# Starts of a graph kernel's edge windows by counting products instead of row fetches, a new order of its loads, and its check column set once

## The diff under test

It has three parts. The row fetches and the counting in the rows go: one product sums differences of every 25th edge's destination (32 heads in a row of 800) over the rows below each start, and the place is counted among these heads, so that a window begins at a head up to 24 edges ahead of the place. All 14 window fetches are issued back to back. The loads of x move to SyncE's queue behind the packed edges, and those of the weights wait until the edges are packed; the first norm's statistics stand ahead of the decoding, its normalising between the decoding of the two halves of the windows, its ReLU goes to ScalarE, and the weight norms move behind the keys. In the build the constant column of `ohh` is written once ahead of the loop, column NB by an operation of its own, and the check column is read twice in 14 groups instead of once in each.

```diff
+HS = 25
+HN = EC // HS
...
-        hcol = sb("hcol", [ER, 1], F32)
-        hdiag = sb("hdiag", [ER, ER], F32)
+        heads = sb("heads", [ER, HN], F32)
+        steps = sb("steps", [ER, HN + 1], F16)
+        before = sb("before", [ER, ER], F32)
...
-        below = T[0:WP, 2 * NP:2 * NP + WG * ER]
-        junk = T[0:WP, 3 * NP:3 * NP + EC]
+        starts = T[0:ER, 2 * NP:2 * NP + NW].bitcast(I32)
+        starts16, below = (T[0:ER, NP:2 * NP].bitcast(F16)[:, i * NW:(i + 1) * NW] for i in range(2))
+        less = T[0:WP, 3 * NP:3 * NP + WG * (HN + 1)].rearrange("p (g n) -> p g n", n=HN + 1)
...
-        check = [z[:, NB * GD:HC * GD] for z in stage]
+        checks = [z.rearrange("p (z c d) -> p z c d", z=HG, d=GD)[:, :, NB, :] for z in stages]
...
             sp.dma_start(packed[0:E].rearrange("(r c) -> r c", c=EC), e_dst).then_inc(S("packed_out"), 16)
             sp.dma_start(packed[E:E + CAP].rearrange("(o c) -> o c", o=1), pad_i[:, :]).then_inc(S("packed_out"), 16)
+            sp.wait_ge(S("x_pad"), 1)
+            sp.dma_start(x_nm[:, 0:NB - 1, :], a["x"][0:(NB - 1) * P, :].rearrange("(b p) d -> p b d", p=P)).then_inc(S("x_in"), 16)
+            sp.dma_start(x_nm[0:NLAST, NB - 1, :], a["x"][(NB - 1) * P:N, :]).then_inc(S("x_in"), 16)
...
+            g.memset(before[:, :], 0.0).then_inc(S("before"), 1)
+            pool.wait_ge(S("before"), 1)
+            g.affine_select(out=before[:, :], in_=ident[0:ER, 0:ER], compare_op=ALU.not_equal, fill=-1.0, base=1,
+                            pattern=[[-1, ER]], channel_multiplier=1).then_inc(S("before"), 1)
+            g.iota(starts, [[WD, NW]], base=0, channel_multiplier=0).then_inc(S("starts"), 1)
...
-            def row_of(w):
-
-                pool.indirect_dma_start(out=rows_i[w % 4], out_offset=None, in_=a["dst"].rearrange("(r c) -> r c", c=EC),
-                                        in_offset=bass.IndirectOffsetOnAxis(ap=small_i[0:WP, 0, w:w + 1], axis=0)
-                                        ).then_inc(S(f"row_in{w % 4}"), 16)
-
-            pool.wait_ge(S("rowidx"), 1)
-            for w in range(4):
-                row_of(w)
+            pool.wait_ge(S("startidx"), 1)
+            pool.wait_ge(S("packed_out"), 32)
             for w in range(WG):
-                pool.wait_ge(S("startidx"), w + 1)
-                if w == 0:
-                    pool.wait_ge(S("packed_out"), 32)
                 pool.indirect_dma_start(out=wa[0][:, w * CAP:(w + 1) * CAP].bitcast(I32), out_offset=None,
                                         in_=packed.rearrange("(e o) -> e o", o=1),
                                         in_offset=bass.IndirectOffsetOnAxis(ap=small_i[0:WP, 1, w:w + 1], axis=0)
                                         ).then_inc(S(f"windows_in{int(w >= WHALVES[0][1])}"), 16)
-                if w + 4 < WG:
-                    row_of(w + 4)
...
             pe.wait_ge(S("heads"), 1)
-            pe.wait_ge(S("ones"), 1)
-            mm(ps[:, 0, 0:ER], ones[0:ER, :], hdiag[:, :], start=True, stop=True).then_inc(S("heads_mm"), 1)
+            pe.wait_ge(S("before"), 2)
+            mm(ps[0:ER, 0, 0:HN], before[:, :], heads[:, :], start=True, stop=True).then_inc(S("heads_mm"), 1)
+            pe.wait_ge(S("below"), 2)
+            for g in range(WG):
+                t = mm(ps[0:WP, 3, g * (HN + 1):(g + 1) * (HN + 1)], below[:, g * WP:(g + 1) * WP], steps[:, :], start=True, stop=True)
+            t.then_inc(S("below_mm"), 1)
...
-            pe.wait_ge(S("norms"), 1)
-            mm(ps[:, 1, 0:4], ones[:, :], bound[:, 0:4], start=True, stop=True).then_inc(S("norms_mm"), 1)
...
                 t.then_inc(S("keys_t"), 1)
+            pe.wait_ge(S("norms"), 1)
+            mm(ps[:, 1, 0:4], ones[:, :], bound[:, 0:4], start=True, stop=True).then_inc(S("norms_mm"), 1)
             pe.wait_ge(S("keys"), len(KEY_QUADS))
+            pe.wait_ge(S("bounds"), 1)
...
-            act.dma_start(x_nm[:, 0:NB - 1, :], a["x"][0:(NB - 1) * P, :].rearrange("(b p) d -> p b d", p=P)).then_inc(S("x_in"), 16)
+            act.wait_ge(S("edges_in"), 32)
+            act.wait_ge(S("pack_ready"), 1)
...
-            act.wait_ge(S("x_pad"), 1)
-            act.dma_start(x_nm[0:NLAST, NB - 1, :], a["x"][(NB - 1) * P:N, :]).then_inc(S("x_in"), 16)
...
+            def copy_keys(half):
+
...
+                for q, (h, kq, g0) in enumerate(KEY_QUADS):
+                    if h != half:
...
+                    act.wait_ge(S("keys_t"), q + 1)
+                    to = keys[:, kq, g0 * WP:(g0 + n) * WP, :] if kq < KU else kw[:, g0 * WP:(g0 + n) * WP, kq - KU, :]
+                    A(to, ps[:, 5 + q % 2, 0:n * WP].unsqueeze(2).broadcast_to([P, n * WP, 2]), ACT.Copy).then_inc(S("keys"), 1)
...
+                for h, (lo, hi) in enumerate(HALVES if name == "l0" else ()):
+                    act.wait_ge(S("ln_ln"), h + 1)
+                    t = A(op[:, lo:min(hi, HB), 0, :], hn[:, lo:min(hi, HB), :], ACT.Relu)
+                    if hi > HB:
+                        t = A(op[0:HP, HB, 0, :], hn[0:HP, HB, :], ACT.Relu)
+                    t.then_inc(S("ln_high"), 1)
...
-            layernorm("l0", after_roots=weight_norms)
-            for q, (half, kq, g0) in enumerate(KEY_QUADS):
-                n = min(4, WG - g0)
-                act.wait_ge(S("keys_t"), q + 1)
-                to = keys[:, kq, g0 * WP:(g0 + n) * WP, :] if kq < KU else kw[:, g0 * WP:(g0 + n) * WP, kq - KU, :]
-                A(to, ps[:, 5 + q % 2, 0:n * WP].unsqueeze(2).broadcast_to([P, n * WP, 2]), ACT.Copy).then_inc(S("keys"), 1)
+            layernorm("l0", after_roots=lambda: copy_keys(0))
+            copy_keys(1)
+            weight_norms()
...
+            link(v.memset(steps[:, HN:HN + 1], 1.0))
+            dve.wait_ge(S("starts"), 1)
+            link(v.tensor_copy(starts16, starts))
             dve.wait_ge(S("dst_in"), 16)
-            link(v.tensor_copy(hcol[:, :], e_dst[:, 0:1]))
-            v.tensor_scalar(hdiag[:, :], ident[0:ER, 0:ER], hcol[:, :], None, ALU.mult).then_inc(S("heads"), 1)
+            v.tensor_copy(heads[:, :], e_dst.rearrange("p (n s) -> p n s", s=HS)[:, :, 0]).then_inc(S("heads"), 1)
+            dve.wait_ge(S("heads"), 1)
+            v.tensor_scalar(below, starts16, heads[:, 0:1], None, ALU.is_gt).then_inc(S("below"), 1)
             dve.wait_ge(S("heads_mm"), 1)
-            below3 = below.rearrange("p (g r) -> p g r", r=ER)
-            link(v.tensor_tensor(below3, ps[0:WP, 0, 0:ER].unsqueeze(1).broadcast_to([WP, WG, ER]),
-                                 wbase[:, :].unsqueeze(2).broadcast_to([WP, WG, ER]), ALU.is_lt))
-            link(v.tensor_reduce(small[0:WP, 0, :], below3, AX.X, ALU.add))
-            link(v.tensor_scalar(small[0:WP, 1, :], small[0:WP, 0, :], -1.0, 0.0, ALU.add, ALU.max))
-            v.tensor_copy(small_i[0:WP, 0, :], small[0:WP, 1, :]).then_inc(S("rowidx"), 1)
+            v.tensor_copy(steps[:, 0:HN], ps[0:ER, 0, 0:HN]).then_inc(S("below"), 1)
+            dve.wait_ge(S("below_mm"), 1)
+            counted = ps[0:WP, 3, 0:WG * (HN + 1)].rearrange("p (g n) -> p g n", n=HN + 1)
+            v.tensor_scalar(small[0:WP, 0, :], counted[:, :, HN], -1.0, 0.0, ALU.add, ALU.max)
+            v.tensor_scalar(small[0:WP, 1, :], counted[:, :, HN], 1.0, float(HS), ALU.min, ALU.mult)
+            link(v.tensor_tensor(less[:, :, 0:HN], counted[:, :, 0:HN], wbase[:, :].unsqueeze(2).broadcast_to([WP, WG, HN]), ALU.is_lt))
+            link(v.tensor_reduce(small[0:WP, 2, :], less[:, :, 0:HN], AX.X, ALU.add))
+            link(v.tensor_scalar(small[0:WP, 2, :], small[0:WP, 2, :], -1.0, 0.0, ALU.add, ALU.max))
+            link(v.tensor_tensor(small[0:WP, 2, :], small[0:WP, 2, :], small[0:WP, 1, :], ALU.mult))
+            v.scalar_tensor_tensor(out=small_i[0:WP, 1, :], in0=small[0:WP, 0, :], scalar=float(EC), in1=small[0:WP, 2, :],
+                                   op0=ALU.mult, op1=ALU.add).then_inc(S("startidx"), 1)
...
-                if w == 5:
+                if w == 0:
...
-                if w == 8:
+                if w == 1:
                     dve.wait_ge(S("mw"), 1)
-                    norm_of = scratch[:, 0:5 * D].rearrange("p (w d) -> p w d", d=D)
+                    norm_of = tmpf[:, 11 * CH - 5 * D:11 * CH].rearrange("p (w d) -> p w d", d=D)
...
-            def first_norm(w):
-
-                if w == 0:
-                    dve.wait_ge(S("x_in"), 32)
-                if w < 9:
-                    statistics(3 * w, min(3 * w + 3, NB))
-                if w == 9:
-                    for lo, hi in HALVES:
-                        variance(lo, hi)
-                if w in (10, 11):
-                    lo, hi = HALVES[w - 10]
-                    dve.wait_ge(S("ln_std"), w - 9)
-                    link(v.reciprocal(st[:, 3, lo:hi], st[:, 2, lo:hi]))
-                    normalise(lo, hi).then_inc(S("ln_ln"), 1)
-
-            for w in range(WG):
-                dve.wait_ge(S(f"row_in{w % 4}"), 16 * (w // 4 + 1))
```

(65 more changed lines are left out.)

## What the kernel has to compute

```python
def _layernorm(x, axis=-1, eps=1e-05):
    m = jnp.mean(x, axis=axis, keepdims=True)
    v = jnp.var(x, axis=axis, keepdims=True)
    return (x - m) / jnp.sqrt(v + eps)
...
    def _sage_conv(x, edge_index, W_l, b_l, W_r):        # twice in _L0_gnn_ref
        src, dst = (edge_index[0], edge_index[1])
        agg = _seg_mean(x[src], dst, x.shape[0])
        return agg @ W_l + b_l + x @ W_r
...
        for _ in range(STEPS):                           # _L1_gnn_ref, STEPS = 3
            t = jnp.einsum('nd,kod->kno', h, W_et) + b_et[:, None, :]
            msg = t[etypes, src]
            a = jax.ops.segment_sum(msg, dst, num_segments=n_nodes)
            h = _gru_cell(a, h, W_ih, b_ih, W_hh, b_hh)
        gate = jax.nn.sigmoid(jnp.concatenate([h, features], axis=1) @ i_w.T + i_b)
        return gate * (h @ j_w.T + j_b)
...
    edge_index = jnp.stack([src, dst])
    deg = jnp.maximum(jax.ops.segment_sum(jnp.ones(dst.shape, jnp.float32), dst, num_segments=3125), 1.0)
    h = jnp.maximum(_layernorm(x, axis=-1), 0.0)
    x = x + _L0_gnn_ref(h, edge_index, L0_gnn_W_l1, L0_gnn_b_l1, L0_gnn_W_r1, L0_gnn_W_l2, L0_gnn_b_l2, L0_gnn_W_r2)
    h = jnp.maximum(_layernorm(x, axis=-1), 0.0)
    x = x + _L1_gnn_ref(h, src, dst, edge_type_4, ...)
    h = jnp.maximum(_layernorm(x, axis=-1), 0.0)
    x = x + _L2_gnn_ref(h, edge_index, L2_gnn_W1, L2_gnn_b1, L2_gnn_W2, L2_gnn_b2)
    h = jnp.maximum(_layernorm(x, axis=-1), 0.0)
    x = x + _L3_gnn_ref(h, L3_gnn_W, L3_gnn_b, deg, deg, src, dst)
    return x
```

## Baseline

| | before |
| --- | --- |
| median of 3 runs | 1735.75 us (1735.03 to 1735.85) |
| the profiled execution, its own time | 1732.56 us |
| its span in the profile | 1730.7 us |
| granted TensorE clock, mean | 0.972 of full speed |
| PE (TensorE matmul) busy | 1581.9 us (91%) |
| PEld (weight load) busy | 945.5 us (55%) |
| DVE (VectorE) busy | 605.8 us (35%) |
| ACT (ScalarE) busy | 361.0 us (21%) |
| POOL (GpSimd) busy | 32.9 us (2%) |
| build groups, 98 of them: L1227 DVE (`ohp`) | 119.4 us, 1219 ns each |
| the same: L1235 DVE (`oho`) | 100.5 us, 1025 ns each |
| the same: L1225 DVE (`ohh`) | 36.1 us, 368 ns each |
| the same: L1218 and L1230 DVE | 8.7 and 8.1 us, 166 ns each; 7.1 us, 72 ns each |
| the same: L526 PE (16 products in a group) | 164.3 us, 273 ns each |

### Its profile

How to read it: one execution, slowest core, us unless ns; L and a number is a source line. 1 busy time by engine, 2 the same in 40 slices (tenths; PEclk the granted TensorE clock), 3 DMA queues, 4 the chain that set the end, 5 groups by cost and what they waited for, 6 DMA issues and landing times.

```text
span 1730.7 us, 25264 instructions
## 1 busy us (share of the span) xinstructions
PE 1581.9 (91%) x9203; PEld 945.5 (55%) x9203; DVE 605.8 (35%) x1272; ACT 361.0 (21%) x537; POOL 32.9 (2%) x40
## 2 busy tenths in 40 slices
PE   1369999989899999999999999999999999799897
PEld 0258888885555555554555555455555557455444
DVE  3899999974592000001000000200000004315332
ACT  0366666650021111111000000100000001101000
POOL 2400000000010000000000000000000000000000
PEclk9679999999999999999999999999999999899999
DMA  6335555544423333332333333233333320133332
GB/s 159 87 86 144 147 149 152 144 138 154 190 101 133 123 119 125 130 133 101 133 133 133 133 133 133 101 133 123 120 125 130 133 100 1 67 127 139 133 107 96
DMA packets 131984, 213.86 MB, mean 124 GB/s; under 512 B 59139, under 2 KB 115194, under 8 KB 117582
## 3 DMA queue, kind: packets, MB, share of 16 engines
q1 hardware_dynamic: 124848, 203.93, 34.6%
q0 software_dynamic: 1568, 5.82, 1.2%
q10 hardware_dynamic: 5502, 3.19, 0.8%
HBM read 170.77 MB, written 42.14 MB: 123 GB/s over the span
## 4 chain that ended last, share of the span: by engine, by line
PE 79%; DVE 10%; issue 7%; ACTq 2%; DVEq 1%; ACT 0%; DMA 0%
PE ps L631 60%; PE ps L741 4%; PE ps L526 3%; DVE ring L1225 1%; PE ps L498 1%; DVE ring L1235 1%; ACTq L814 1%; DVE hr L1076 1%; PE ps L751 1%; PE ps L747 1%; PE ps L750 1%; PE ps L746 1%; PE ps L749 1%; PE ps L745 1%; DVE bst L1053 1%
## 5 line engine op out<-in xcount | busy, mean ns | idle before, releaser
L631 PE MATMUL ps<-ring,op 128*128 128x448 fp8e4 x5488 | 1051.4, 354 | 16.5 <-DVE op L1085 14.6
L631 PEld LDWEIGHTS ps<-ring,op 128*128 128x128 f16 x5488 | 538.8, 98 | 527.2 <-issue 19.9
L1470 DVE TENSOR_TENSOR tmp<-ps,T 128x448 f32<-128x448 f32 x21 | 13.1, 625 | 743.9 <-PE ps L741 743.9
L526 PE MATMUL ps<-ring 128*128 128x104 f16 x1568 | 164.3, 273 | 27.0 <-DVE ring L1235 23.5
L526 PEld LDWEIGHTS ps<-ring 128*128 128x128 f16 x1568 | 142.4, 114 | 45.1 <-DVE ring L1235 36.7
L983 ACT ACTIVATE tmp<-ps 128x448 f32<-128x448 f32 x84 | 45.5, 541 | 538.7 <-PE ps L631 538.7
L1227 DVE TENSOR_TENSOR ring<-iota,tmp 128x2048 f16<-128x2048 f16 x98 | 119.4, 1219 | 8.8 <-PE ps L526 8.8
L1235 DVE TENSOR_TENSOR ring<-ring,T 128x1664 f16<-128x1664 f16 x98 | 100.5, 1025 | 13.6 <-DVE ring L1230 1.9
L917 ACT ACTIVATE ring<-ps 128x832 uint16<-128x832 f32 x98 | 79.6, 864 | 37.8 <-PE ps L526 36.8
L917 ACT ACTIVATE hr<-ps 128x832 uint16<-128x832 f32 x98 | 79.7, 864 | 36.7 <-PE ps L526 36.3
L987 ACT ACTIVATE tmp<-ps,brz 128x448 f32<-128x448 f32 x21 | 13.3, 634 | 271.5 <-PE ps L749 271.5
(11 more groups left out here) (242 smaller groups left out, 1002.0 us busy)
## 6 DMA issues: line engine op xcount, KB each, us to landing
ring<-adjacency SPq DMA_DIRECT2D x112, 1400.0 KB, 6.0
adjacency<-ring SPq DMA_DIRECT2D x49, 384.0 KB, 2.7
adjacency<-hr SPq DMA_DIRECT2D x49, 384.0 KB, 2.7
adjacency<-ring SPq DMA_DIRECT2D x98, 8.0 KB, 2.3
adjacency<-hr SPq DMA_DIRECT2D x98, 8.0 KB, 2.3
out<-x_nm SPq DMA_DIRECT2D x1, 1536.0 KB
T<-in_dst SPq DMA_DIRECT2D x1, 390.6 KB
T<-in_src SPq DMA_DIRECT2D x1, 390.6 KB
```

What stands on the lines that cost most here:

```text
L526: t = mm(ps[:, q * 2 + w % QW // 4, at:at + OC].rearrange("p (k c two) -> p k c two", k=KM, two=2), ohp[:, s, w, :], oho[:, s, w, :, :, :] ...
L631: t = mm(ps[:, bank, 0:CH].rearrange("p (g d) -> p g d", d=GD), op[:, b, r, :], ring8[:, slot, b], start=(b == 0 and r == 0), stop=(b == H ...
```

## Expected

Preparation and build were taken to lie wholly on the path, VectorE pacing the build, the rest TensorE's and unchanged. 1735.75 - 16 (build) - 15 (preparation) = 1704 us, range 1692 to 1715.

## Measured

Run time went down by 2.2%.

| | before | after |
| --- | --- | --- |
| median of 4 runs each | 1735.39 us (1734.90 to 1735.85) | 1697.90 us (1696.32 to 1700.05) |
| ratio, 95% interval | | 0.9784 (0.9770 to 0.9798) |
| the profiled execution, its own time | 1732.56 us | 1700.05 us |
| its span | 1730.7 us | 1697.7 us |
| first `ohh` instruction of the build | 100.14 us | 85.79 us |

The kernel is 37.5 us faster by the medians. The two traces differ by 33.0 us, because the profiled execution of before ran 2.8 us under its median and that of after 2.2 us above. In the traces the build starts 14.35 us sooner, lasts 256.06 us instead of 275.65 us (19.6 us less), and what follows is 1.0 us longer. The build of before ended at 375.79 us, not at about 369 us as said above; no step of the argument uses that figure.

A forecast was written before the change was run, and what follows sets the result against it.

The forecast's parts named there:

- about 369 us: Time up to which the build was said to run in the kernel before the change.
- The term of the build: Build, paced by VectorE: forecast 16 us shorter, with part of the gain taken back at TensorE.
- About 2.49 us remain: One VectorE group of the build: 2.68 us less 0.30 and 0.02, plus about 0.09 and 0.05 us.
- a column of 14 groups at 36.8 us: Build: a column was put at 36.8 us against 39.2 us, including TensorE's extra products.
- The stretch of 0.30 us: Build, each group: the check and the rewritten constant with the wait on it take 0.30 us, which goes.
- The build then starts near 85 us, 15 us sooner: Preparation: without row fetches and packed store ahead of the windows, it ends near 85 us instead of 100.14 us.
- The first window fetch: Preparation: window fetches start near 23 us instead of 35.10 us, all 14 issued by 41 us.
- The path named as the last one: Preparation's end: key copies start near 60 us after the weight products; 24 pairs take 20 us, with the ReLU between halves.
- the codes: Preparation: decoded windows, forecast ready at about 67 us.
- the low parts: Preparation: VectorE's last operations on the normalised features, forecast at 77 us, before the keys end.
- Slower if the weight loads ... delay the weight products: Preparation: held-back weight loads, issued over 33 us, delay products and keys; build starts near 120 us, 1745 us; slower 0.02.
- The price of 1745 us: Whole kernel: time forecast if the build starts near 120 us and TensorE keeps its pace.

## Looking back

### Why the prediction was right, and where its terms were off

The prediction was 1704 us, with 16 us gained in the build and 15 us in the first stage. Measured were 1697.9 us. The direction and both places held. The term of the build was too small, and in the first stage a wait was missed that hardly touched the sum. (The exact sum of the terms, 1735.75 - 16 - 15, is 1704.75 us.)

**The main cause.** The gain has two parts that add. The new build alone, put into the kernel before, took 1716.1 us against 1735.4 us; the new first stage alone, with the old build, took 1715.5 us. In the build it is one small operation with the wait on it: the constant column of `ohh` was rewritten in each of the 98 groups by a memset of 0.07 us, and `oho`, the next large operation, waited for it. With this rewriting put back, and `ohh` compared in one operation again, the changed kernel took 1716.5 us, 18.6 us more, and its groups 2.68 us instead of 2.42 us: as long as before the change. No run kept the memset without the wait, so the two were not told apart by a run; in the trace of this one the start of `oho` lies 0.30 us further behind that of `ohp` than in the changed kernel (1.44 against 1.14 us), and half of that, 0.15 us, is idle time of VectorE that ends with the memset. In the first stage VectorE had 18.8 us less work, above all the 14 counts in fetched rows (14.6 us in 14 operations of 1.04 us), and 4.4 us more idle time. The decoding of the windows, for which VectorE had first to be through with the counts, began at 40.6 us instead of 73.7 us.

**"About 2.49 us remain" of a group, a column of 14 groups at 36.8 us, the build 16 us shorter: right in kind, too small.** A plain group takes 2.42 us. With the two wide checks, which each add 0.29 us to a group of their own, the mean over 14 groups is 2.46 us. A column takes 36.4 us (from one long wait of VectorE for TensorE, ended at 135.44 us, to the next, ended at 171.88 us). The build became 19.6 us shorter, 3.6 us more than I gave it. By 2.68 - 2.46 = 0.22 us a group 98 groups would give 21.6 us; that the rest is lost to TensorE, as the prediction has it, fits with VectorE waiting 2.9 us longer for it (11.7 us instead of 8.8 us).

**The stretch of 0.30 us from the start of the check to that of `oho`, put down to the check, the rewriting and the wait together.** As a sum it held, as parts not: the check was free. With the constant rewritten and the check read only twice in 14 groups the period stayed at 2.68 us. With the check read in each group and the constant written once the kernel took 1702.4 us, 4.5 us more than the change, because the same read of 0.18 us then moves the next operation back by 0.10 us. The Trainium skill's page "VectorE: DVE Perf Modes", in the section "The DRAIN you can't avoid", tells of a chain of eight copies that took the same time with a semaphore after each as with one after the last only. For the short operation here the measurement is another, and it decides: `oho` started 0.22 us after a memset of 0.07 us that it waited for, with 0.15 us of idle time, and 0.10 us after a reduction of 0.18 us that it did not wait for.

**"The build then starts near 85 us, 15 us sooner": right by size, and partly by luck.** It started at 85.79 us, 14.35 us sooner. The first window fetch (forecast near 23 us) was issued at 23.25 us, the last ended at 40.4 us (forecast 41 us). The path named as the last one, the key copies on ScalarE, came out nearly as forecast: they began at 62.2 us (forecast near 60 us) and ended at 84.9 us. But on VectorE I had the codes, which are the decoded windows, at 67 us and the low parts, which are VectorE's last operations on the normalised features, at 77 us; the codes were ready at 77 us and the low parts at 85.1 us, because VectorE idled 10.9 us for the roots of the norm. ScalarE takes the roots only behind its copy of the weight products. The step that failed is that I let only the keys wait for the weight products and not the norm. That this second path ended only 0.2 us behind the keys, and so hardly cost anything, is luck. The chain itself was seen: with the two small weight operations, for which the weight products wait, ahead of the decoding, the kernel took 1688.7 us, 9.2 us less, and the build started at 75.6 us.

**"Slower if the weight loads ... delay the weight products", 1745 us: it did not come.** The loads were issued from 15.7 to 35.1 us, in 19 us and not in 33 us. With x ahead of them on their queue again they took 26 us (1.7 to 28.0 us), so the rest of the 33 us went with the row fetches or with something else that changed. The weight products waited for the bias copy on VectorE at 50.9 us, not for a load. The price of 1745 us does not follow from its own terms: a build that starts 20 us later and keeps its gain of 16 us gives 1740 us, and one that loses the gain 1756 us. With the loads in their old order the kernel took 1699.8 us, 1.9 us more: the order of the loads, a third of the change by its title, is worth next to nothing. In the old order the decoding waited for the windows, in the new one for x, and it began at 41.5 us in the one and at 40.6 us in the other.

**What is left of the 6 us.** Forecast were 31 us, measured 37.5 us. In the traces the build gave 3.6 us more than forecast, the first stage 0.65 us less, and what follows the build took 1.0 us longer. That last part is TensorE's clock in one place: 50 products right behind the build took 7.45 us before the change and 8.49 us after it. In the 4 us in which they start the granted clock was 0.81 before, mostly the upper of the two levels of 2.4 and 1.2 GHz, and 0.52 after, close to the lower; TensorE had been idle for 2.8 us ahead of them in both. From there to the end both traces take the same time (1338.2 and 1338.0 us). The other 4.5 us lie between traces and medians: the traces differ by 33.0 us. How the first stage's gain divides between the counting gone, the fetches gone and the new order of VectorE's work was not tried.

### What to carry to other kernels

Look between the starts of instructions, not at their durations: a memset of 0.07 us cost 0.26 us in each of 98 groups, since the next large operation waited for it. A small operation inside such a stretch was free here, and cost 0.10 us once the wait was gone, so price it only together with the wait that hides it. And before loads are reordered, find what the stage ends with: here it was two small operations placed 10 us late in one engine's order, worth 9.2 us, where the order of all loads was worth 2 us. A load moved ahead of another helps only as far as the work behind both starts sooner: here the windows came 6.9 us sooner and x later, and that work started 0.9 us sooner.

### What the runs showed of the hardware that was not expected

Two independent VectorE operations overlap: behind `ohp` of 1.22 us the next one started 1.14 us after it, when it was `oho` (175.44 - 174.30), and 1.13 us after it when it was the reduction of the check (192.08 - 190.95), while the memset started 1.22 us after it (194.72 - 193.50). The three operations of the two-part `ohh` and `ohp` start 0.27 and 0.08 us apart though the first two take 0.35 and 0.20 us.

In the first 60 us the load of one tensor slowed another much: the edge types, issued at 1.5 us, were waited for until 12.40 us when only the edges were loaded, and until 19.91 us with x and the weights beside them. In the kernel before, which had the row fetches as well but also other work on VectorE, it was until 23.24 us.

The same 50 products of TensorE right behind the build, each time after an idle time of 2.8 to 3.2 us, took 8.4 to 8.5 us in the changed kernel, with the loads in the old order and with the weights' operations first, and 7.2 to 7.5 us in the other five kernels.
